# Routing that scatters whole rows with gate and destination into the experts' lists, read back by plain transfers

### Which function is being tuned?

```python
def moe_ffn(x, gate_w, exp_w1, exp_w2, sh_w1, sh_w2):      # x: 8192 tokens x 128, HID = 512, E = 8, K = 2
    sh = silu(einsum('nd,hd->nh', xf, sh_w1))
    sh = einsum('nh,dh->nd', sh, sh_w2)                    # shared expert, for every token
    logits = einsum('nd,ed->ne', xf, gate_w)
    topk_vals, topk_idx = top_k(logits, K)
    topk_gates = softmax(topk_vals)
    gates = zeros((n, E)).at[arange(n)[:, None], topk_idx].set(topk_gates)
    h = silu(einsum('nd,ehd->neh', xf, exp_w1))
    eo = einsum('neh,edh->ned', h, exp_w2)
    sel = einsum('ned,ne->nd', eo, gates)
    return (sh + sel).reshape(b, s, d)
```

### What does the change do?

The entries of the lists become whole rows: 128 values of the normed token, then gate and destination (520 bytes). ScalarE writes the normed rows into `packed`, VectorE copies them for the second pick, and GpSimd scatters rows from there; the store of `rows`, the fetch of the lists, their turning and the source table are gone. In the expert stage SyncE reads each tile of a list with one plain transfer whose address comes from a table, up to 12 tiles ahead, and VectorE converts the tile's destinations. Unused slots of a list must hold a zero row and a spare destination, so the whole list area of 520-byte rows is laid from a blank: ScalarE issues 8 x 512 rows of 520 bytes (2.1 MB) for each group, three groups at the start and then one in each ST, three groups ahead; before, one transfer of 528 KB did it for all. `packed` and `slot` have one buffer where `entry` and `slot` had two.

```diff
-    queue = nc.dram_tensor("queue", (E * CAP + E * P, 2), F32).ap()
-    queue_t = queue.rearrange("(j s) f -> j (s f)", s=P)
-    rows = nc.dram_tensor("rows", (tokens, P), F32).ap()
+    queue = nc.dram_tensor("queue", (E * CAP + E * P, P + 2), F32).ap()
+    laid = queue[0:E * CAP].rearrange("(e r) f -> e r f", e=E)
...
-        hn = sb("hn", [P, TILES, P])
-        entry = sb("entry", [P, 2, 2, TILES, 2])
+        packed = sb("packed", [P, 2, TILES, P + 2])
...
-        XR, AHEAD = 12, 8
-        rowbuf = prob[:].rearrange("p n (s d) -> p (n s) d", d=P)
+        XR = 12
+        rowbuf = prob[:].rearrange("p n s -> p (n s)")[:, 0:XR * (P + 2)].rearrange("p (s d) -> p s d", d=P + 2)
...
 # SyncE
-            sp.dma_start(queue_t, pads.rearrange("(j s) f -> j (s f)", s=P)).then_inc(s_route, 16)
...
-            after(sp, "pe_s0", groups - 1, TILES - 1)
+            after(sp, "pe_pt1", groups - 1, 4 * TILES - 1)
+            sp.wait_ge(s_queue, 16 * 2 * TILES * groups)
+            sp.wait_ge(s_table, 1)
             sp.wait_ge(s_base, 16 * groups)
-            for g in range(groups):
-                sp.wait_ge(pe2_t, (g + 1) * (HC + 2))
-                sp.dma_start(qk[:, g], base4[g]).then_inc(s_again, 16)
+            for j in range(tiles):
+                where = sp.value_load(tile_id[0:1, j:j + 1], min_val=0, max_val=E * (CAP // P) + E - 1)
+                if j >= XR:
+                    sp.wait_ge(dve2_y, j - XR + 1)
+                sp.dma_start(rowbuf[:, j % XR], queue[bass.ds(where * P, P)]).then_inc(s_x2[j % XR], 16)
+                if j % HC == HC - 1 and j // HC < groups:
+                    sp.dma_start(qk[:, j // HC], base4[j // HC]).then_inc(s_again, 16)
...
 # GpSimd
                         if t == 0:
                             after(pool, "dve_slot", ib, 0)
+                            pool.wait_ge(s_pads[ib % 4], 16 * (ib // 4 + 1))
...
                             nc.gpsimd.indirect_dma_start(
-                                out=queue, out_offset=bass.IndirectOffsetOnAxis(ap=slot[:, ib % 2, k, t:t + 1], axis=0),
-                                in_=entry[:, ib % 2, k, t], in_offset=None).then_inc(s_queue[ib % 2], 16)
+                                out=queue, out_offset=bass.IndirectOffsetOnAxis(ap=slot[:, k, t:t + 1], axis=0),
+                                in_=packed[:, k, t], in_offset=None).then_inc(s_queue, 16)
...
-            for j in range(AHEAD):
-                fetch(j)
             for j in range(tiles):
-                if j + AHEAD < tiles:
-                    fetch(j + AHEAD)
                 pool.wait_ge(dve2_y, j + 1)
-                nc.gpsimd.indirect_dma_start(out=parts, out_offset=bass.IndirectOffsetOnAxis(ap=dst[:, j:j + 1], axis=0),
+                nc.gpsimd.indirect_dma_start(out=parts, out_offset=bass.IndirectOffsetOnAxis(ap=dst[:, j % 4:j % 4 + 1], axis=0),
                                              in_=ye[:, j % 4], in_offset=None).then_inc(s_y[j % 4], 16)
...
 # ScalarE
+            def lay(g):
+
+                act.dma_start(laid[:, g * G:(g + 1) * G], pads[0:E]).then_inc(s_pads[g % 4], 16)
...
                         if not is_zero(ib):
-                            act.wait_ge(s_rows, 16 * ib)
+                            act.wait_ge(s_queue, 16 * 2 * TILES * ib)
                         for t in range(TILES):
-                            ins = nc.scalar.mul(hn[:, t], h3[:, ib % 3, t, 0:P], rstd1[:, ib % 2, 2, t:t + 1])
+                            ins = nc.scalar.mul(packed[:, 0, t, 0:P], h3[:, ib % 3, t, 0:P], rstd1[:, ib % 2, 2, t:t + 1])
...
                     elif kind == "ST":
-                        after(act, "act_hn3", ib, 0)
-                        act.dma_start(rowsg[ib], hn[:]).then_inc(s_rows, 16)
+                        if ib + 3 < groups:
+                            lay(ib + 3)
                         after(act, "dve_acc", ib, 0)
                         act.dma_start(baseg[ib], acc[:]).then_inc(s_base, 16)
...
+            for g in range(3):
+                lay(g)
+            act.dma_start(laid[:, tokens:], pads[0:E, 0:P]).then_inc(s_tail, 16)
+            act.dma_start(queue[E * CAP:], pads[E:].rearrange("e r f -> (e r) f")).then_inc(s_tail, 16)
...
 # VectorE, step LG
+                        after(dve, "act_hn3", ib, 0)
+                        if not is_zero(ib):
+                            dve.wait_ge(s_queue, 16 * 2 * TILES * ib)
+                        nc.vector.tensor_copy(packed[:, 1, :, 0:P], packed[:, 0, :, 0:P])
...
 # VectorE, the tables: all tiles' places from the counts alone
+            made(nc.vector.tensor_tensor(skipped, passed, used[:].unsqueeze(1).to_broadcast([P, tiles, E]), ALU.mult))
+            made(nc.vector.tensor_reduce(before_j[:], skipped, AX.X, ALU.add))
...
+            nc.vector.scalar_tensor_tensor(out=tile_id[:], in0=owner[:], scalar=float(CAP // P), in1=before_j[:], op0=ALU.mult,
+                                           op1=ALU.add).then_inc(s_table, 1)
...
 # VectorE, expert stage
-                nc.vector.tensor_scalar(ye[:, j % 4], down_bank(j)[:, 0:P], gate[:, j:j + 1], None,
+                slot_j = rowbuf[:, j % XR]
+                nc.vector.tensor_copy(dst[:, j % 4:j % 4 + 1], slot_j[:, P + 1:P + 2])
+                nc.vector.tensor_scalar(ye[:, j % 4], down_bank(j)[:, 0:P], slot_j[:, P:P + 1], None,
                                         ALU.mult).then_inc(dve2_y, 1)
```

More of the change, by code:

```diff
@@ L151, in build @@
     m2g = m2.rearrange("(g t p) k -> g p t k", t=TILES, p=P)
-    queue = nc.dram_tensor("queue", (E * CAP + E * P, 2), F32).ap()
-    queue_t = queue.rearrange("(j s) f -> j (s f)", s=P)
-    rows = nc.dram_tensor("rows", (tokens, P), F32).ap()
-    rowsg = rows.rearrange("(g t p) d -> g p t d", t=TILES, p=P)
+    queue = nc.dram_tensor("queue", (E * CAP + E * P, P + 2), F32).ap()
+    laid = queue[0:E * CAP].rearrange("(e r) f -> e r f", e=E)
     parts = nc.dram_tensor("parts", (2 * tokens + 2 * E * P, P), F32).ap()
@@ L238, in build @@
         ranks, ranked = sb("ranks", [P, TILES, E]), sb("ranked", [P, 2, TILES, E])
-        slot, slot_f = sb("slot", [P, 2, 2, TILES], I32), sb("slot_f", [P, 2, TILES])
+        slot, slot_f = sb("slot", [P, 2, TILES], I32), sb("slot_f", [P, 2, TILES])
         fill = sb("fill", [P, E])
@@ L242, in build @@
             sb(n, [P, TILES]) for n in ("top1", "top2", "keymax", "gap", "e2", "den", "g1", "g2"))
[L243 to L247, removed]
+        route_s = sb("route_s", [P, 8 + 64 + 64 + tiles + 2 * (tokens // P)])
+        r_first = route_s[:, 0:8]
+        r_full, r_upto = route_s[:, 8:72], route_s[:, 72:136]
+        r_tile = route_s[:, 136:136 + tiles]
+        r_dst = route_s[:, 136 + tiles:].rearrange("p (g k t) -> p g k t", k=2, t=TILES)
         more = part_s[:].rearrange("p n g -> p (n g)")[:, 0:E * 64].rearrange("p (e k) -> p e k", e=E)
@@ L254, in build @@
         owner = sb("owner", [P, tiles])
[L255 to L263, removed]
-        XR, AHEAD = 12, 8
-        rowbuf = prob[:].rearrange("p n (s d) -> p (n s) d", d=P)
+        skipped = k1_flat[:, tiles * E:2 * tiles * E].rearrange("p (j e) -> p j e", e=E)
+        before_j = sb("before_j", [P, tiles])
+        tile_id, tile_exp = sb("tile_id", [P, tiles], I32), sb("tile_exp", [P, tiles], I32)
+        dst = sb("dst", [P, 4], I32)
+        XR = 12
+        rowbuf = prob[:].rearrange("p n s -> p (n s)")[:, 0:XR * (P + 2)].rearrange("p (s d) -> p s d", d=P + 2)
         xTe = nT[:, 0:2 * P].rearrange("p (n s) -> p n s", n=2)
@@ L318, in build @@
         s_base = sem("base_stored")
-        s_queue = [sem(f"queued{r}") for r in range(2)]
+        s_queue = sem("queued")
+        s_pads, s_tail = [sem(f"pads_laid{r}") for r in range(4)], sem("last_pads_laid")
         s_exp = sem("load_experts")
-        s_route, s_table, s_lists = sem("route_loaded"), sem("tables_ready"), sem("lists_loaded")
-        pe2_l, s_rows = sem("lists_turned"), sem("rows_stored")
+        s_route, s_table = sem("route_loaded"), sem("tables_ready")
         s_x2 = [sem(f"rows_fetched{r}") for r in range(XR)]
@@ L553, in iteration @@
                             after(pool, "dve_slot", ib, 0)
+                            pool.wait_ge(s_pads[ib % 4], 16 * (ib // 4 + 1))
                             if is_zero(ib):
-                                pool.wait_ge(s_route, 16 * 3)
+                                pool.wait_ge(s_tail, 32)
                         for k in range(2):
                             nc.gpsimd.indirect_dma_start(
-                                out=queue, out_offset=bass.IndirectOffsetOnAxis(ap=slot[:, ib % 2, k, t:t + 1], axis=0),
-                                in_=entry[:, ib % 2, k, t], in_offset=None).then_inc(s_queue[ib % 2], 16)
+                                out=queue, out_offset=bass.IndirectOffsetOnAxis(ap=slot[:, k, t:t + 1], axis=0),
+                                in_=packed[:, k, t], in_offset=None).then_inc(s_queue, 16)
             iteration(-2, "C")
```

(40 more changed lines are left out.)

### What does the profiler show before the change?

The page is one execution under the profiler, slowest core; times in us unless marked ns, Lnnn a source line. Parts: engine busy times, 40 slices in busy tenths (PEclk is TensorE's granted clock), DMA queues, the critical chain, the costliest instruction groups (busy, mean ns, idle before and its releaser), DMA issues. The chain is left out here.

```text
span 2112.1 us, 56234 instructions
## 1 busy us (share of the span) xinstructions
PE 1806.9 (86%) x21708; PEld 1272.9 (60%) x21708; DVE 1484.5 (70%) x2784; ACT 1196.2 (57%) x2609; POOL 1147.6 (54%) x1100
## 2 busy tenths in 40 slices
PE   5888999998999999898989898999887668888870
PEld 2556656565656566665656565666564367777760
DVE  3867968787878787787968787978654445555652
ACT  0466666666757666666666666767675223333330
POOL 4445546464636455555546454636343167777773
PEclk8899999999999999999999999999997779999995
DMA  6332222222222222222222222222101012222116
GB/s 175 85 76 63 47 71 57 65 62 61 57 71 62 60 57 70 71 57 71 55 62 62 66 57 61 57 70 58 35 19 76 21 47 72 68 72 67 52 55 234
DMA packets 124851, 142.91 MB, mean 68 GB/s; under 512 B 46712, under 2 KB 94464, under 8 KB 124320
## 3 DMA queue, kind: packets, MB, share of 16 engines
q1 hardware_dynamic: 90928, 106.83, 20.4%
q0 software_dynamic: 12880, 18.12, 3.0%
q10 hardware_dynamic: 20784, 14.37, 2.1%
HBM read 47.36 MB, written 22.17 MB: 33 GB/s over the span
## 5 line engine op out<-in xcount | busy, mean ns | idle before, releaser
L852 DVE TENSOR_REDUCE rowmax<-banks 128x16 f32<-128x1024 f32 x192 | 233.2, 1215 | 164.1 <-PE banks L1129 117.2
L644 ACT ACTIVATE prob<-prob 128x1024 f32<-128x1024 f32 x192 | 203.1, 1058 | 156.3 <-DVE prob L857 155.8
L656 ACT COPY probT<-turn 128x512 f32<-128x512 f32 x384 | 206.9, 590 | 66.3 <-PE turn L1151 65.5
L857 DVE TENSOR_TENSOR prob<-banks,rowmax 128x1024 f32<-128x1024 f32 x192 | 235.0, 1224 | 6.6
L557 POOL DMA_INDIRECT queue<-entry,slot x128 | 129.2, 1009 | 177.1 <-DVE slot L956 148.5
L1151 PEld LDWEIGHTS turn<-ident_s,prob 128*128 128x128 f32 x1536 | 179.1, 146 | 74.5 <-ACT prob L644 40.1
L1151 PE MATMUL turn<-ident_s,prob 128*128 128x128 f32 x1536 | 212.3, 283 | 8.4 <-POOL prob L521 6.4
L521 POOL TENSOR_TENSOR prob<-prob,rowinv 128x1024 f32<-128x1024 f32 x64 | 121.5, 1899 | 178.9 <-DVE rowinv L873 178.9
L515 POOL TENSOR_TENSOR qk<-qk,part_m 128x512 f32<-128x512 f32 x128 | 161.1, 1274 | 76.9 <-DMA part_m<-part_s 76.6
L637 ACT COPY v<-banks 64x512 f32<-64x512 f32 (+1 forms) x320 | 152.1, 494 | 88.6 <-PE banks L1094 85.6
L515 POOL TENSOR_TENSOR wide<-wide,part_m 128x512 f32<-128x512 f32 x128 | 161.6, 1276 | 52.6 <-DMA part_m<-part_s 52.3
(11 more groups left out here) (159 smaller groups left out, 3879.7 us busy)
## 6 DMA issues: line engine op xcount, KB each, us to landing
part_m<-part_s SPq DMA_DIRECT2D x512, 128.0 KB
k<-parts SPq DMA_DIRECT2D x32, 256.0 KB, 4.3
x_s<-in_x SPq DMA_DIRECT2D x16, 256.0 KB, 3.2
c_s<-in_ctx SPq DMA_DIRECT2D x16, 256.0 KB, 3.4
residual<-in_x SPq DMA_DIRECT2D x16, 256.0 KB, 2.9
m_s<-in_m SPq DMA_DIRECT2D x32, 128.0 KB
rows<-hn ACTq DMA_DIRECT2D x16, 256.0 KB, 3.6
base<-acc ACTq DMA_DIRECT2D x16, 256.0 KB, 4.6
```

Source lines behind the costliest of these rows:

```text
L644: done(nc.scalar.activation(pr, pr, ACT.Exp, scale=float((D1 if a else D0) ** -0.5)), stream("act_exp", a))
L656: done(nc.scalar.copy(probT[:, 4 * half:4 * half + 4], turn[:, half, :]), stream("act_pt", a))
L852: link(nc.vector.tensor_reduce(rowmax[:], sc, AX.X, ALU.max), "A" if a else "Z")
L857: done(nc.vector.tensor_tensor(pr, sc, rowmax[:].unsqueeze(2).to_broadcast([P, H, S]), ALU.subtract), stream("dve_sub", a))
```

### How long did it take before?

| | |
|---|---|
| time, median of 3 runs | 2104.02 us (2103.72 to 2114.15) |
| the profiled execution, its own time | 2114.26 us |
| its span | 2112.1 us |
| busy: PE / DVE / ACT / POOL | 1806.9 / 1484.5 / 1196.2 / 1147.6 us |
| main stage, 300 to 400 us: busy PE / DVE / POOL | 92.94 / 79.30 / 54.78 us of 100 |
| expert stage, 1900 to 2000 us: busy PE / DVE / ACT / POOL | 85.74 / 59.15 / 37.42 / 76.30 us of 100, granted clock 1.00 |
| chain that ended last, by line | POOL L594 6%, POOL L584 5%, all others 1% or less |
| DMA issue to landing: pads to `queue`, 528 KB | 5.0 us |
| DMA issue to landing: a group's `x_s`, 256 KB | 3.2 us, median of 16 |

### What was predicted before the run?

Expert stage bound by GpSimd at 2.56 us a tile, then TensorE at 2.20, taken as 2.25 with coupling. Terms -42 - 8 + 20 + 6 + 4 = -20 us gave 2084 us, range 2044 to 2126.

### What happened to the run time?

Run time went up by 3.1%.

The changed kernel takes 2175.14 us (median of 4 runs, 2173.22 to 2177.84) against 2107.02 us for the kernel before: 1.031 of it (95% interval 1.029 to 1.033), 3.1% slower. The forecast was 2084 us, faster.

The account below looks back on a forecast made before the run.

Parts of the forecast that it names:

- the expert stage would gain, by 42 us: Expert stage: with the fetch off GpSimd, a tile takes 2.25 us instead of 2.56, over 136 tiles 42 us less.
- the step between the stages would save 8 us: Between the stages: rows can be asked for once the last scatter has landed, VectorE's table steps hidden; 8 us less.
- a blank would cost 1.5 us in a group, 20 us in all: Main stage: each blank runs beside the next x_s (slack about 2 us) and partner moves; 13 groups, 20 us more.
- the blanks at the start would cost 6 us: Kernel start: the 7 MB of blanks laid there cost 6 us more.
- VectorE's row copies would cost 4 us: Stage where TensorE is 93% busy: VectorE's copies of rows cost 4 us more.
- The way to slower that was named: Blanks delay loads and partner moves by 5 us or more in 13 groups: 65 us, about 2129 us; slower 0.27.

### Why was the prediction wrong?

**The main cause.** The changed kernel is 3.1% slower (2175 for 2107 us) because of the blanks that it lays: 2.1 MB copied from DRAM to DRAM for each group, issued at the moment when the last partner move of the group (the DMAs that exchange blocks of rows of a projection, which GpSimd then adds), the bias swap (the DMAs that exchange halves of the masks) and the next group's loads are in flight. The partner move then lands after 13.5 us, GpSimd idles 10.4 us for it, and TensorE 8.8 us for GpSimd; the group period goes from 98.8 to 109.2 us. Three blanks and two smaller ones at the very start hold a partner move for 32 us and make the start 29.5 us longer. With both, the main stage is 158 us longer, more than the expert stage (82 us), the step before it (9.5 us) and the end (6.5 us) give back; the two profiled executions lie 60 us apart. Added alone to the kernel before, these transfers cost 161 us (2273.1 us, one run); moved to a moment 12 us later in each group, with none at the very start, they cost nothing that shows in the steady groups (97.7 us each), and the changed kernel takes 2007.5 us, 5.0% under the kernel before.

**That the expert stage would gain, by 42 us.** The mechanism was right and the size was half: it gained 82 us. The forecast took 2.25 us a tile from TensorE's busy time of 2.20 us and VectorE's 2.1 us, both read while GpSimd set the pace. Freed of it, TensorE needs 1.89 us a tile (52.9 tiles in 100 us, busy throughout), VectorE's weight copy falls from 0.565 to 0.428 us and the 0.42 us of idle time ahead of it to 0.02 us. The same 17 matmuls a tile were busy for 2.20 us in the one stage and for 1.89 us in the other, both at a granted clock of 1.00: busy time in a stage that another engine paced was here an upper bound on the need, not the need.

**That the step between the stages would save 8 us.** Right: from the end of the last scatter into the lists to the first expert matmul it was 15.7 us before (1694.6 to 1710.3) and is 6.2 us after (1852.8 to 1859.0), 9.5 us less.

**That a blank would cost 1.5 us in a group, 20 us in all.** This is the step that failed and turned the sign. In the 11 groups between the fifth and the sixteenth `x_s` (the load of a group's tokens) it cost 10.4 us each. The forecast worked out the slack of `x_s`, 2 us; it named the partner moves but did not look up the slack of the one issued in the same microsecond as the blank. In the kernel before, GpSimd already waited 0.2 to 2.0 us for that move in each of these groups, and the first score matmul of the next attention began 0.1 to 1.6 us after GpSimd was done with it: there was next to no slack. `x_s`, which the forecast looked at, landed after 10.9 us instead of 3.2 and cost nothing by itself: TensorE waited for it 5.0 us in the whole run, 6.8 us before. The length of a blank, 12 to 20 us, held (12 us in the trace); what ran beside it was read too narrowly.

**That the blanks at the start would cost 6 us.** This term failed in the same way. They cost 29.5 us: the partner moves of the first group are issued from 14 us on, and one landed only after 32 us, beside 120 packets of 2.0 us (15.8 to 47.5 us) and 32 of 1.5 us (until 52.1 us).

**That VectorE's row copies would cost 4 us.** Nothing shows: with the blanks moved the group period is 97.7 us, 1.1 us under that of the kernel before, row copies included. The store of the rows is gone as well there, so a small cost that it hides is not excluded.

**The way to slower that was named** was this one, blanks that delay loads and partner moves. It was priced at 5 us a group, 65 us in all, and 6 us for the start; the groups lost 10.4 us each and the start 29.5 us.

**How the blank holds up the others.** Three things of it were tried at the same place. In packets of 2,080 bytes instead of 53,248 GpSimd's wait for the partner move all but went (2.6 us at the most), but ScalarE stood 4.5 us at its next issue, and the period was 106.8 us. In packets of 8,320 bytes the wait of GpSimd is halved (5.05 us) but TensorE waits 4.4 us for the bias swap, and the period is 106.0 us. With 16 outer pieces instead of 8, in runs of 16,640 bytes, 10.9 to 14.2 packets run at once in the mean instead of 7.1 to 7.6, the blank is over in 7.1 to 9.7 us instead of 12, and the period is 104.2 us. The Trainium skill, "DMA: Bandwidth & Descriptors", section "Why a DMA increments its semaphore by 16 and not by 1", says that a transfer is spread over the largest number of engines up to 16 that divides its slowest dimension on both sides; this trace agrees in the means, while the peaks are a little higher (9 to 10 packets at once for an outer size of 8, 17 to 19 for 16). The same page, "Queues, rings and completion order", says that an engine takes turns between queues a packet at a time; that the partner move's 4 KB packets, of 0.16 to 0.28 us each, landed sooner beside smaller packets agrees with it. How much of the gain from 16 pieces is their number and how much their smaller packets was not separated, and none of the three brought the period back to 98.8 us, as issuing the blank 12 us later did.

### What carries over to other kernels?

Before a bulk copy is put into a pipeline, list the transfers in flight during its whole length and look at the slack of each one's first reader; the copy belongs where that list is empty or its readers have room, here 12 us further on. A copy whose outermost dimension was 8 had little more than half as many packets in flight as one of 16 (7.1 to 7.6 against 10.9 to 14.2), so try another order of the dimensions in large copies. Where one engine paces a stage, take the busy time of the others as the most that they need: here TensorE's 2.20 us a tile became 1.89.

### What did the runs show of the hardware that was not expected?

- A DRAM to DRAM copy of 2.1 MB went as 40 packets of 53,248 bytes, 2.0 to 2.3 us each, 7 to 8 at once in the mean and 10 at the most: 10.7 to 11.2 us with little beside it, 11.9 to 12.9 us beside other transfers.
- The same copy in 1024 packets of 2,080 bytes made ScalarE, which had issued it, stand 4.51 us at its next transfer's issue; with 256 packets that issue took 0.50 us.
- VectorE's 128x512 copy took 0.565 us in the mean while GpSimd issued an indirect transfer every 1.28 us, and 0.428 us while it issued one every 1.89 us.
- The granted clock was 0.50, the lower of its two levels (1.2 of 2.4 GHz), from 884.6 to 894.8 us: in the last 5.6 us of TensorE's stall of 8.8 us (881.4 to 890.2 us) and for 4.6 us of work after it. Four transposes there took 1.06 us that took 0.60 us in the kernel before. Over the 11 groups the granted clock was 0.91 instead of 0.95, and TensorE was busy for 94.2 us a group instead of 91.9.
